# DLRM tower on eight cores: a fifth looked-up chunk, row numbers spread by TensorE, longer idle steps between gathers, and first-layer parts in two rounds

## The chip, the cores and the metric

The kernel runs on all 8 cores of one Trainium2 chip. Each core takes 256 of the 2048 samples, and the cores don't talk to each other. The metric is device time in microseconds (us) of the slowest core.

## The reference

Forty embedding tables are looked up, every pair of the 40 vectors goes through a bilinear form with a 32x32 matrix of its own, and the 780 numbers, with 16 dense ones, go through three layers:

```python
e = jnp.stack([tbl_0[ids[:, 0]], ..., tbl_39[ids[:, 39]]], axis=1)   # 2048 x 40 x 32
z = jnp.einsum('bke,kef,bkf->bk', e[:, I, :], W, e[:, J, :])         # all 780 pairs i < j
h = jnp.concatenate([z, dense_ctx], axis=1)                          # 2048 x 796
h = jnp.maximum(h @ W_top1 + b_top1, 0.0)                            # 512
h = jnp.maximum(h @ W_top2 + b_top2, 0.0)                            # 256
y = h @ W_top3
```

Tables have 1000, 1250, 12500 or 125000 rows. Everything is float32.

## The kernel before, in words

**Chunks.** The 40 fields are packed in 10 chunks of 4. A chunk is one tile `et[:, c, :]` of 128 partitions (4 fields x 32) by 256 samples. A chunk comes about in one of two ways.

*Looked up (hot), chunks 0, 1, 3, 5.* The 16 fields have small tables, which lie whole in SBUF (`hot_rows`), cut in blocks of 128 rows. For a block, VectorE compares the row numbers of the samples (`hot_ids`, int16, the same in all 128 partitions) with the partition's own row number (`compare`, L580). That gives a one-hot matrix of 128x1024. For some steps (`ON_ACT`) ScalarE makes it in two instructions instead (`distance` L514, `compare` L520). TensorE multiplies the block with it in 4 column tiles, that is 8 matmul records, since float32 runs as two passes (`look_up`, L653). There are 36 such steps: 8, 8, 10 and 10. ScalarE then takes the sum to `et` (`take`, L528). The row numbers are loaded by SyncE with a DMA that repeats them in all partitions (`load_ids`, L426), 256 KB a chunk.

*Gathered (cold), chunks 2, 4, 6, 7, 8, 9.* VectorE adds the table's start to the row numbers (`find`, L585). GpSimd issues 8 indirect DMAs per chunk (L484), 48 in all. From the eleventh on, each follows an add of 128 columns that does nothing but take time (L483). VectorE transposes the landed rows to `et` (`turn`, L592).

**Sets.** The pairs are done in 25 sets of two groups. For set k TensorE runs `transform(k)` (16 matmul records, L680, or partly L676), which fills two of the three PSUM slots `t_ps`. VectorE multiplies each group with the other chunk (`products`, L604, two per set, 128x1024). TensorE then sums the products of the set before with a 0/1 matrix to `z_ps` (`sum_products`, L697 for 512 columns or L703 for 256). `transform(k)` waits until VectorE has made the first product of set k-1. A new chunk is first needed at set 0 (chunks 0, 1), 1, 2, 4, 6, 9, 12, 16 and 20 (chunks 2 to 9).

**Order.** `work()` writes out one list, `PLAN`, and every engine walks through it, taking its own steps. First come the `find`s and the 16 lookups of chunks 0 and 1. Then each set follows: the one-hots of the lookups beside it, the `turn` of a chunk, the transform and the products, the sums of the set before, the lookups beside it (`LOOKUPS_BESIDE`: 6, 4, 2, 3, 3, 2 for sets 0 to 5), and then the parts.

**Parts.** The first dense layer (7 blocks of 128 rows by 4 column blocks m) is not left to the end. `PART_AT` says after which set a block is multiplied (`part`, L720; two matmul records for each). A round of parts goes over all m through one PSUM bank (`aux_ps`), and ScalarE takes it out once for each m (`take`, L528). There were three rounds: one block for each m after sets 6 to 9, two after sets 11 to 16, two after sets 19 to 22. GpSimd adds the rounds up (L494). `await_bank` makes TensorE wait until the bank's last content is taken. The lookups use the same bank.

**Loads.** SyncE issues the first loads at once (row numbers and rows of the hot chunks, the pair matrices of sets 0 to 5). It then waits until chunk 4 is gathered, and issues the rest as a second burst: pair matrices (`load_w`), W_top1 and so on.

**Start.** TensorE runs 9 warm-up matmuls of 128x256 (18 records, L733) on zeros while the loads are on their way.

Of the kernel before, what the change touches and what calls it, by code (L numbers as in the profile page):

```python
# [29 lines left out]
HOT_AT = (0, 1, 3, 5)  # L30
# [129 lines left out]
WARM_UPS = 9  # L160
# [4 lines left out]
PART_AT = (((6,), (7,), (8,), (9,)),  # L165
           ((11, 11), (12, 12), (13, 14), (15, 16)),
# [21 lines left out]
LOOKUPS_BESIDE = (6, 4, 2, 3, 3, 2)  # L188
# [63 lines left out]
IDLE_COLUMNS = 128  # L252
# [54 lines left out]
def lay_out_core(inputs, core):  # L307
# [6 lines left out]
    return {"hot_ids": np.ascontiguousarray(low_halves),  # L314
# [4 lines left out]
def dlrm_tower_kernel(nc, x, out):  # L319
# [3 lines left out]
    with ctx:  # L323
# [146 lines left out]
        def _(pool):  # L470
            nc.gpsimd.memset(idle[:, :, :], 0.0).then_inc(idled, 1)
            for c in range(COLD):

                pool.wait_ge(rows_known, c + 1)
                for j in range(BLOCKS):
                    i = c * BLOCKS + j
                    if FREE_GATHERS <= i < PACED_BY_LOOKUPS:
# [93 lines left out]
        def _(dve):  # L571
            def compare(j):
                c, k = HOT_STEPS[j]
                if not any(HOT_STEPS[x][0] == c and not ON_ACT[x] for x in range(j)):
# [19 lines left out]
            def products(g):  # L594
# [207 lines left out]
```

## Time and profile before

| what | us |
|---|---|
| three timed runs, median | 118.29 |
| three timed runs, range | 117.97 to 119.92 |
| the profiled execution, its own time | 117.41 |
| its span on the slowest core (core 5) | 115.8 |
| spans of the 8 cores in it | 107.9 to 115.8 |
| busy on core 5: TensorE / VectorE / ScalarE / GpSimd | 102.4 / 81.6 / 35.8 / 73.4 |

The span goes from a core's first to its last instruction; the profiled execution's time is 1.6 us more than the longest span. T0 in the text is the start of the first transform (L676), on which all 25 sets hang.

### The profile page before, as it was taken

To read this page: it belongs to the slowest core of one execution; us is meant where nothing else is said; L and a number is where in the kernel's file an instruction comes from. 1 tells how busy PE (TensorE), PEld (TensorE's weight loads), DVE (VectorE), ACT (ScalarE), POOL (GpSimd) and SP (SyncE) were. 2 spreads that over 40 slices of the span, in tenths; PEclk is the share of its full clock that TensorE was granted. 3 is DMA by queue.
4 is the path that set the end of the run, shared out by engine and by line. 5 is a ranking of instruction groups with operands and counts; after the bars stand their busy time and mean duration, and the time that the engine had idled before them with its cause. 6 is when DMAs were issued, how large, how long until landed. Compare 5 with 4: busy or idle time off the path is not lost.

```text
span 115.8 us, 2811 instructions; the slowest of 8 cores (107.9 to 115.8 us)
## 1 busy us (share of the span) xinstructions
PE 102.4 (88%) x1054; PEld 54.5 (47%) x1054; DVE 81.6 (71%) x93; ACT 35.8 (31%) x51; POOL 73.4 (63%) x99
## 2 busy tenths in 40 slices
PE   4968994989989997999989978998879999899991
PEld 3745752425544443443444434543426555445860
DVE  0339995198999985696997579588889877763510
ACT  4039954940479980210220110101021101101510
POOL 1377447898898988898888988889880222200000
PEclk9999999999999999999999999999999999999998
DMA  1999999401048999971100000000000000000000
GB/s 22 142 325 168 270 286 269 141 10 16 11 128 236 301 289 307 329 229 23 11 11 13 10 11 11 17 10 7 11 6 6 0 0 0 6 0 0 3 6 0
DMA packets 5189, 10.53 MB, mean 91 GB/s; under 512 B 1832, under 2 KB 2744, under 8 KB 5048
## 3 DMA queue, kind: packets, MB, share of 16 engines
q1 hardware_dynamic: 3464, 9.53, 29.1%
q0 software_dynamic: 1536, 0.79, 4.5%
q8 instruction: 9, 0.15, 0.5%
q10 hardware_dynamic: 176, 0.03, 0.2%
q14 instruction: 4, 0.03, 0.1%
HBM read 10.35 MB, written 0.00 MB: 89 GB/s over the span
## 4 chain that ended last, share of the span: by engine, by line
PE 73%; DVE 9%; issue 5%; DMA 5%; ACT 4%; SPq 0%; DVEq 0%; ACTq 0%
PE t_ps L680 23%; PE aux_ps L653 13%; PE z_ps L697 8%; DVE prod L604 7%; PE aux_ps L720 7%; PE z_ps L703 6%; DMA hot_ids_sb<-in_hot_ids 5%; PE t_ps L676 5%; PE t_ps L653 4%; PE t_ps L772 3%; PE t_ps L727 3%; ACT onehot L514 2%; ACT onehot L520 2%; DVE onehot L580 1%; PE aux_ps L727 1%
## 5 line engine op out<-in xcount | busy, mean ns | idle before, releaser
L604 DVE TENSOR_TENSOR prod<-t_ps,et 128x1024 f32<-128x1024 f32 x50 | 58.9, 1219 | 19.1 <-PE t_ps L680 17.6
L484 POOL DMA_INDIRECT rows<-in_tables,row_of x48 | 47.6, 993 | 14.5 <-issue 8.1
L680 PE MATMUL t_ps<-et,w 32*128 32x256 f32 x360 | 26.5, 402 | 3.5 <-DVE prod L604 2.9
L680 PEld LDWEIGHTS t_ps<-et,w 32*128 32x128 f32 x360 | 16.5, 184 | 14.3 <-issue 14.1
L580 DVE TENSOR_SCALAR onehot<-hot_ids_sb,numbers_sb 128x1024 f32<-128x1024 int16 (+1 forms) x25 | 17.8, 774 | 3.2 <-DMA hot_ids_sb<-in_hot_ids 3.2
L483 POOL TENSOR_TENSOR idle_to<-idle 128x128 f32<-128x128 f32 x38 | 19.5, 513 | 0.7
L653 PE MATMUL aux_ps<-onehot,hot_rows 128*32 128x256 f32 x212 | 17.5, 382 | 2.0 <-issue 0.8
L697 PE MATMUL z_ps<-prod,pick_sb 128*32 128x512 f32 x128 | 17.4, 603 | 0.0
L514 ACT ACTIVATE onehot<-hot_ids_sb,numbers_sb 128x1024 f32<-128x1024 int16 x11 | 12.5, 1141 | 5.4 <-DMA hot_ids_sb<-in_hot_ids 4.6
L653 PEld LDWEIGHTS aux_ps<-onehot,hot_rows 128*32 128x32 f32 x212 | 8.3, 109 | 11.1 <-issue 8.6
L720 PE MATMUL aux_ps<-z,w_sb 128*128 128x256 f32 x40 | 12.4, 415 | 0.0
L494 POOL TENSOR_TENSOR h_part<-h_part 128x256 f32<-128x256 f32 x8 | 5.7, 726 | 10.3 <-ACT h_part L528 10.3
L520 ACT ACTIVATE onehot<-onehot 128x1024 f32<-128x1024 f32 x11 | 11.6, 1058 | 0.9
L528 ACT ACTIVATE h_part<-aux_ps 128x256 f32<-128x256 f32 x8 | 3.1, 384 | 27.4 <-PE aux_ps L720 27.4
L720 PEld LDWEIGHTS aux_ps<-z,w_sb 128*128 128x128 f32 x40 | 6.4, 188 | 10.3 <-issue 10.0
L703 PE MATMUL z_ps<-prod,pick_sb 128*32 128x256 f32 x144 | 9.8, 386 | 0.0
L733 PE MATMUL t_ps<-z 128*128 128x256 f32 x18 | 6.2, 518 | 1.6 <-DVE z L611 1.6
L676 PE MATMUL t_ps<-et,w 64*128 64x256 f32 x40 | 5.7, 401 | 2.1 <-issue 1.6
L534 ACT ACTIVATE z<-z_ps 128x256 f32<-128x256 f32 (+1 forms) x5 | 2.3, 470 | 16.0 <-PE z_ps L703 9.1
L733 PEld LDWEIGHTS t_ps<-z 128*128 128x128 f32 x18 | 4.8, 273 | 2.6 <-issue 1.6
L703 PEld LDWEIGHTS z_ps<-prod,pick_sb 128*32 128x32 f32 x144 | 3.7, 109 | 4.7 <-issue 3.3
L653 PE MATMUL t_ps<-onehot,hot_rows 128*32 128x256 f32 x64 | 4.4, 382 | 1.4 <-DVE onehot L580 1.4
(30 smaller groups left out, 37.9 us busy)
## 6 DMA issues: line engine op xcount, KB each, us to landing
w_sb<-in_w SPq DMA_DIRECT2D x1, 1536.0 KB
hot_rows<-in_hot SPq DMA_DIRECT2D x2, 640.0 KB
hot_ids_sb<-in_hot_ids SPq DMA_DIRECT2D x4, 256.0 KB, 6.0
hot_rows<-in_hot SPq DMA_DIRECT2D x2, 512.0 KB
rows<-in_tables,row_of POOLq DMA_INDIRECT x48
w<-in_pairs SPq DMA_DIRECT2D x1, 704.0 KB
w<-in_pairs SPq DMA_DIRECT2D x2, 320.0 KB
w<-in_pairs SPq DMA_DIRECT2D x1, 576.0 KB
```

The lines of the kernel that those rows point to most:

```text
L483: nc.gpsimd.tensor_tensor(idle_to[:, i - PACED_BY_LOOKUPS], idle[:, 0], idle[:, 1], ALU.add)
L484: nc.gpsimd.indirect_dma_start(rows[:, c, j, :], None, x["tables"], bass.IndirectOffsetOnAxis(ap=row_of[:, c, j:j + 1], axis=0),).then_inc ...
L514: nc.scalar.activation(to, hot_ids[:, c], ACT.Abs, bias=numbers[:, ROW_NUMBERS + k:ROW_NUMBERS + k + 1],).then_inc(distance_made, 1)
L520: nc.scalar.activation(to, to, ACT.Relu, bias=1.0, scale=-1.0).then_inc(onehot_made_act, 1)
L580: nc.vector.tensor_scalar(onehot[:, j % ONEHOT_SLOTS, first:PER, :], hot_ids[:, c, first:PER, :], numbers[:, k:k + 1], None, ALU.is_equal) ...
L604: nc.vector.tensor_tensor(prod[:, g % PROD_SLOTS].rearrange("p (b h) n -> p b (h n)", h=size), t_ps[g % T_SLOTS][:, :, :].rearrange("p b ( ...
L653: last = nc.tensor.matmul(bank_of(("look", c))[s * DIM:(s + 1) * DIM, 0:TB], hot_rows[:, j, s, :], onehot[:, j % ONEHOT_SLOTS, s, :], star ...
L676: last = nc.tensor.matmul(to, w[from_, at + n // 2, :], et[from_, chunk[1] + n // 2, :], start=True, stop=True, tile_position=(from_.start ...
L680: last = nc.tensor.matmul(to, w[from_, at, :], et[from_, chunk[1], :], start=True, stop=True, tile_position=(n * DIM, 0))
L697: last = nc.tensor.matmul(z_ps[tile * DIM:(tile + 1) * DIM, :], pick[:, SLOT[g], :], prod[:, g % PROD_SLOTS, 2 * v:2 * v + 2, :], start=(g ...
L703: last = nc.tensor.matmul(z_ps[u * DIM:(u + 1) * DIM, 0:TB], pick[:, SLOT[g], :], prod[:, g % PROD_SLOTS, u, :], start=(g == FIRST_OF[run] ...
L720: last = nc.tensor.matmul(aux_ps[:, 0:TB], w1[:, t, m * P:(m + 1) * P], z[:, t, :], start=(t == blocks[0]), stop=(t == blocks[-1]))
```

## The change

The diff, cut to its core:

```diff
-HOT_AT = (0, 1, 3, 5)
+HOT_AT = (0, 1, 3, 5, 7)
+SPREAD = 2
-ON_ACT = [j in (4, 8, 13, 17, 20, 24, 27, 29, 31, 33, 35) ...]
+ON_ACT = [j in (4, 8, 13, 17, 20, 24, 27, 29, 31, 33, 35, 37, 39, 41, 43, 45) ...]
-WARM_UPS = 9
+WARM_UPS = (3, 3)
-PART_AT = (((6,), (7,), (8,), (9,)),
-           ((11, 11), (12, 12), (13, 14), (15, 16)),
+PART_AT = (((12, 12, 13), (13, 14, 14), (15, 15, 16), (16, 17, 17)),
            ((19, 19), (20, 20), (21, 21), (22, 22)))
-LOOKUPS_BESIDE = (6, 4, 2, 3, 3, 2)
+LOOKUPS_BESIDE = (6, 4, 2, 3, 3, 2, 2, 2, 1, 2, 2, 1)
-    plan = [("find", n) for n in range(COLD)]
+    plan = []
...
+        if j == FIRST_LOOKUPS - 1:
+            plan += [("find", n) for n in range(2, COLD)]
-IDLE_COLUMNS = 128
+IDLE_SLOTS = 10
+IDLE_COLUMNS = 352
 sync:
             sp.dma_start(cold_ids[:, :, :], x["cold_ids"]).then_inc(cold_ids_loaded, 16)
+            sp.wait_ge(cleared, 1)
+            sp.dma_start(first_ids[0:P:DIM, :, :], x["first_ids"]).then_inc(first_ids_loaded, 16)
             for h in range(2):
-                load_ids(h)
                 load_rows(h)
...
             sp.dma_start(w1[:, 0:EARLY_BLOCKS, :], ...)      # EARLY_BLOCKS: 1 before, 3 after
             sp.dma_start(b1[:, :], x["b1"]).then_inc(w1_loaded[0], 16)
+            load_ids(4)
+            load_rows(4)
             load_w(4)
 scalar, ahead of its steps of the plan:
+            act.wait_ge(ids_spread, 1)
+            for s in range(2, PER):
+                nc.scalar.activation(hot_ids[:, 0, s, :], spread_bank(0, s), ACT.Copy)...
+            act.wait_ge(ids_spread, 2)
+            for n in range(2):
+                nc.scalar.activation(hot_ids[:, 1, 2 * n:2 * n + 2, :], t_ps[1 + n][:, :, 0:TB], ACT.Copy)...
 vector:
-                dve.wait_ge(t_ready, g + 1)
+                    dve.wait_ge(t_ready, g + 2)          # only where g is even
+            nc.vector.memset(first_ids[:, :, :], 0).then_inc(cleared, 1)
             nc.vector.memset(z[:, 0, :], 0.0).then_inc(warm_up_made, 1)
+            nc.vector.memset(ones[:, :], 1.0).then_inc(ones_made, 1)
...
+            find(0)
+            dve.wait_ge(first_ids_loaded, 16)
+            nc.vector.tensor_copy(first_ids_f[:, :, :], first_ids[:, :, :]).then_inc(first_ids_cast, 1)
+            find(1)
+            dve.wait_ge(ids_spread, 1)
+            nc.vector.tensor_copy(hot_ids[:, 0, 0:2, :], t_ps[0][:, :, 0:TB]).then_inc(spread_taken_dve, 1)
 tensor:
-                pe.wait_ge(prod_made, g + 1)
+                if g % 2 or g >= NG - 2:
+                    pe.wait_ge(prod_made, g + 1)
+            def warm_up(times, to):
+                for _ in range(times):
+                    nc.tensor.matmul(to[:, 0:TB], z[:, 0, 0:P], z[:, 0, :], start=True, stop=True)
+            def spread_ids(h):
+                for s in range(PER):
+                    rows_of = slice(s * DIM, (s + 1) * DIM)
+                    last = nc.tensor.matmul(spread_bank(h, s), ones[rows_of, :],
+                                            first_ids_f[rows_of, h, :], start=True, stop=True,
+                                            tile_position=(s * DIM, 0))
+                last.then_inc(ids_spread, 1)
+            warm_up(WARM_UPS[0], aux_ps)
+            pe.wait_ge(ones_made, 1)
+            pe.wait_ge(first_ids_cast, 1)
+            for h in range(SPREAD):
+                spread_ids(h)
+            pe.wait_ge(spread_taken_dve, 1)
+            warm_up(WARM_UPS[1], t_ps[0][:, 1, :])
```

In words: chunk 7 is looked up, not gathered (10 more lookups, beside sets 6 to 11; 8 gathers fewer). The row numbers of chunks 0 and 1 come as 4 lines in 4 partitions, each the first of 32 rows of which the others are zero. A matmul with ones over those 32 rows puts the line into all 128 partitions of PSUM, and VectorE and ScalarE copy it to `hot_ids`. The idle add has 352 columns. The two first rounds of parts become one of three blocks for each m, after sets 12 to 17. VectorE waits for both groups of a transform at once, and TensorE no longer waits ahead of the first sum of a set. The `find`s of the later chunks come after the first 16 lookups.

## Rows read from the trace of the kernel before

**Rows 1.** Cores view, span and granted clock of two cores.
```profile
core 1: 107.9 us, clock 1.000
...
core 5: 115.8 us, clock 0.996
```

**Rows 2.** Chain that ended last, core 5: start us, us, what.
```profile
1.52 6.01 DMA hot_ids_sb<-in_hot_ids
...
7.62 1.43 DVE onehot L580 x2
...
17.79 1.64 issue
19.43 1.13 PE t_ps L676 x8
```

**Rows 3.** Timeline of core 5, first 8 us: start, us, engine, line, operation.
```profile
1.06 0.39 SPq L440 DMA_DIRECT2D cold_ids_sb<-in_cold_ids  x1
...
1.19 0.27 DVE L611 MEMSET z<- 128x256 f32 x1 [1.19 <-PEq L787]
...
1.60 6.16 PE L733 MATMUL t_ps<-z 128*128 128x256 f32 x18 [1.60 <-DVE z L611]
...
3.49 0.90 DVE L585 TENSOR_SCALAR row_of<-cold_ids_sb,numbers_sb 128x8 int32<-128x8 int32 x6 [2.03 <-DMA numbers_sb<-const_numbers]
```

**Rows 4.** Timeline of core 1, first lookups and first transform.
```profile
9.33 3.66 PE L653 MATMUL t_ps<-onehot,hot_rows 128*32 128x256 f32 x64 [0.77 <-DVE onehot L580]
...
17.09 1.13 PE L676 MATMUL t_ps<-et,w 64*128 64x256 f32 x8 [0.65 <-ACT et L528]
```

**Rows 5.** Windows of core 0: stretch, us, busy and count per engine, PEclk, DMA, GB/s.
```profile
12.00:14.00 2.00, 1.83 (x20) 1.05 (x24) 2.00 (x4) 1.18 (x2) 0.00 (x0) 0.50 1.06 364
...
16.00:18.00 2.00, 2.00 (x44) 1.26 (x40) 1.89 (x3) 1.91 (x3) 1.70 (x2) 1.00 0.95 340
```

**Rows 6.** TensorE's timeline on core 5: lookups of sets 0 and 5, transforms of sets 6, 12, 18.
```profile
21.13 5.33 PE L653 MATMUL aux_ps<-onehot,hot_rows 128*32 128x256 f32 x48
...
45.35 0.63 PE L653 MATMUL aux_ps<-onehot,hot_rows 128*32 128x256 f32 x6 [0.84 <-issue]
45.91 1.15 PE L680 MATMUL t_ps<-et,w 32*128 32x256 f32 x16
...
63.45 1.15 PE L680 MATMUL t_ps<-et,w 32*128 32x256 f32 x16
...
82.68 1.15 PE L680 MATMUL t_ps<-et,w 32*128 32x256 f32 x16 [0.43 <-DVE prod L604]
```

**Rows 7.** Chain of core 5: a sum of products, and four part matmuls.
```profile
47.06 0.99 PE z_ps L697 x8
...
62.45 1.06 PE aux_ps L720 x4
```

**Rows 8.** TensorE's timeline on core 1: the six lookups beside set 0.
```profile
18.80 2.80 PE L653 MATMUL aux_ps<-onehot,hot_rows 128*32 128x256 f32 x48
```

**Rows 9.** Groups by form, core 5: busy us, mean ns of one, idle before.
```profile
L604 DVE TENSOR_TENSOR prod<-t_ps,et 128x1024 f32<-128x1024 f32 x50 | 58.9, 1219 | 19.1 <-PE t_ps L680 17.6 <-issue 1.3 <-DVE et L592 0.2
...
L528 ACT ACTIVATE h_part<-aux_ps,b_sb 128x256 f32<-128x256 f32 x4 | 1.9, 475 | 9.8 <-issue 9.8
```

**Rows 10.** Timeline of core 1: the last chunk's transpose, at set 20.
```profile
82.08 0.45 DVE L592 STREAM_TRANSPOSE et<-rows 128x256 f32<-128x256 f32 x1 [1.98 <-DMA rows<-in_tables,row_of]
```

**Rows 11.** GpSimd's adds on core 1: duration min/median/max in ns, first and last start.
```profile
L483 POOL TENSOR_TENSOR idle_to<-idle x38: 459/466/897, 18.2 to 79.0; 128x128 f32<-128x128 f32 x38
...
L494 POOL TENSOR_TENSOR h_part<-h_part x8: 713/722/740, 80.6 to 91.1; 128x256 f32<-128x256 f32 x8
```

**Rows 12.** Timeline of core 1 around 36.5 us, VectorE and GpSimd.
```profile
36.47 1.03 DVE L580 TENSOR_SCALAR onehot<-hot_ids_sb,numbers_sb 128x1024 f32<-128x1024 int16 x1
...
37.01 0.80 POOL L483 TENSOR_TENSOR idle_to<-idle 128x128 f32<-128x128 f32 x1
```

**Rows 13.** SyncE's timeline on core 5: the second burst of loads begins.
```profile
32.16 0.33 SPq L436 DMA_DIRECT2D w<-in_pairs  x1
```

More of the change, by code:

```diff
@@ L47 @@
 BLOCKS_BEFORE = [sum(ROW_BLOCKS[:c]) for c in range(HOT + 1)]
+SPREAD = 2
 HOT_STEPS = [(c, k) for c in range(HOT) for k in range(ROW_BLOCKS[c])]
-ON_ACT = [j in (4, 8, 13, 17, 20, 24, 27, 29, 31, 33, 35) for j in range(len(HOT_STEPS))]
+ON_ACT = [j in (4, 8, 13, 17, 20, 24, 27, 29, 31, 33, 35, 37, 39, 41, 43, 45) for j in range(len(HOT_STEPS))]
 ROW_NUMBERS = max(ROW_BLOCKS)
@@ L313, in lay_out_core @@
     low_halves = np.ascontiguousarray(ids[:, list(HOT_FIELDS)].T).astype(np.int32).view(np.int16)[:, ::2]
-    return {"hot_ids": np.ascontiguousarray(low_halves),
+    first = ids[:, list(HOT_FIELDS[:SPREAD * PER])].T.reshape(SPREAD, PER, TB).transpose(1, 0, 2)
+    return {"first_ids": np.ascontiguousarray(first),
+            "hot_ids": np.ascontiguousarray(low_halves[SPREAD * PER:]),
             "cold_ids": np.ascontiguousarray(cold_ids).reshape(P, COLD, BLOCKS),
@@ L336, in dlrm_tower_kernel @@
         numbers = sb("numbers_sb", [P, 2 * ROW_NUMBERS + COLD])
+        first_ids = sb("first_ids_sb", [P, SPREAD, TB], INT32)
+        first_ids_f = sb("first_ids_f", [P, SPREAD, TB])
+        ones = sb("ones", [P, P])
         cold_ids = sb("cold_ids_sb", [P, COLD, BLOCKS], INT32)
@@ L355, in dlrm_tower_kernel @@
         idle = sb("idle", [P, 2, IDLE_COLUMNS])
-        idle_to = sb("idle_to", [P, COLD * BLOCKS - PACED_BY_LOOKUPS, IDLE_COLUMNS])
+        idle_to = sb("idle_to", [P, IDLE_SLOTS, IDLE_COLUMNS])
         t_ps = [pb(f"t_ps{s}", [P, 2, BANK]) for s in range(T_SLOTS)]
@@ L364, in dlrm_tower_kernel @@
         numbers_loaded = sem("numbers_loaded")
+        cleared = sem("cleared")
+        ones_made = sem("ones_made")
+        first_ids_loaded = sem("first_ids_loaded")
+        first_ids_cast = sem("first_ids_cast")
+        ids_spread = sem("ids_spread")
+        spread_taken_act = sem("spread_taken_act")
+        spread_taken_dve = sem("spread_taken_dve")
         cold_ids_loaded = sem("cold_ids_loaded")
@@ L479, in _ @@
                     elif i >= PACED_BY_LOOKUPS:
-                        if i == PACED_BY_LOOKUPS:
-                            pool.wait_ge(idled, 1)
-                        nc.gpsimd.tensor_tensor(idle_to[:, i - PACED_BY_LOOKUPS], idle[:, 0], idle[:, 1], ALU.add)
+                        n = i - PACED_BY_LOOKUPS
+                        if n % IDLE_SLOTS == 0:
+                            pool.wait_ge(idled, n + 1)
+                        nc.gpsimd.tensor_tensor(idle_to[:, n % IDLE_SLOTS], idle[:, 0], idle[:, 1],
+                                                ALU.add).then_inc(idled, 1)
                     nc.gpsimd.indirect_dma_start(
@@ L574, in compare @@
                 if not any(HOT_STEPS[x][0] == c and not ON_ACT[x] for x in range(j)):
-                    dve.wait_ge(hot_ids_loaded[c], 16)
+                    if c < SPREAD:
+                        dve.wait_ge(spread_taken_dve, 1)
+                        dve.wait_ge(spread_taken_act, 2 + 2 * c)
+                    else:
+                        dve.wait_ge(hot_ids_loaded[c], 16)
                 if j >= ONEHOT_SLOTS:
```

18 lines of the change are left out of this document (14 added, 4 removed).

## The prediction

> **What bounds the kernel now.** I read the cores view first. Core 5 takes 115.8 us and core 1 107.9 [rows 1], so the slowest core holds nearly 8 us that another doesn't spend on the same work. The chain of core 5 shows the first part of it: nothing but the row numbers' load until 7.5 us, the first one-hot at 7.62, then lookups, a pause of 1.64 us and the first transform, T0, at 19.43 [rows 2]. On core 1 T0 is 17.09, with a pause of 0.65 [rows 4]. After T0 core 5 takes 96.4 us (115.8 - 19.43) and core 1 90.8. TensorE's timeline shows where: the 48 records of six lookups took 5.33 us on core 5 [rows 6] and 2.80 on core 1 [rows 8], and set 5 has another pause of 0.84 [rows 6]. In both, nothing that the profile shows was waited for. So there is a start bound by a load, then sets bound by TensorE, and on top pauses of some 3.3 us that strike one core and not another.
>
> Of a set: the transform costs 1.08 (1.15 less the overlap with what follows), the sum of products 0.99 and four part matmuls 1.06 [rows 7]; a lookup is 2.80 / 6 = 0.47 [rows 8]. Where TensorE has only transform and sum, VectorE's products set the pace: 0.43 idle [rows 6] + 1.08 + 0.99 + about 0.1 = 2.6. Two lookups, or two blocks of a part, beside a set are therefore no longer hidden.
>
> **The change part by part.** I sum on core 5's profiled execution.
>
> *The start.* The 6.01 us load [rows 2] goes. In its place: a clear of 128x512, by the clear of 256 columns in 0.27 [rows 3] about 0.54, so done at 1.75; the issue at about 1.85; landing after what the small loads took (issued 1.06, VectorE free to use them at 3.49 [rows 3], so at most 2.4), at 4.0 to 4.3; a cast (0.4, between the clear's rate and the compare's 0.7 for 1024 columns [rows 2]) to 4.6; 8 spreading records of 0.06 to 0.12, with fill, to about 5.8; copies of 0.6 on VectorE and two of nearly 0.4 on ScalarE, to 6.6. So compare 0 begins at about 6.7, not at 7.62. Cover on ScalarE: two more copies of 0.6 come before its first distance, and it had been waiting for lookups later, so 1.2 us late costs nothing; if that cover is thin, 0 to 0.5. TensorE: warm-ups 6 records at 6.16 / 18 = 0.34 [rows 3], the spreads, then 6 more records after VectorE's copy, 6.6 to 8.6. Then 16 lookups. On core 1 they began at 9.33 and the transform followed 7.76 us later [rows 4]; from 8.6 that gives 16.4, while VectorE's 13 compares of 0.68 from 6.7 end at 15.6 and the last lookup, the take and the wait add 1.1 to 1.4. I take T0 = 17.0 on every core: -2.4 on core 5, -0.1 on core 1. The `find`s behind the lookups delay nothing, since gather 17 is the first to need `find` 2.
>
> *Ten lookups beside sets 6 to 11, no parts there.* Before, set 6 starts at 45.91 and set 12 at 63.45 [rows 6]: 17.54. After: a set with two lookups takes 1.08 + 0.99 + 2 x 0.47 = 3.0; that is sets 6, 7, 10, and set 9, where VectorE has a transpose, a compare and two products, 3.3; set 8, whose transform has 64-row tiles (by the 1.13 of its first half [rows 4] and half of 1.08, 1.7), one lookup, 3.2; set 11, one lookup, 2.6. Sum 18.1: +0.6. VectorE carries 0.71 for a compare [rows 2] and two products of up to 1.22 [rows 9] in each, up to 3.1: a second bound at the same height. ScalarE's five steps lie beside it.
>
> *Parts of three blocks at sets 12 to 17.* Before, set 12 to 18 is 82.68 - 63.45 = 19.23 [rows 6]. After, each set has two blocks: 1.08 + 0.99 + 1.06 = 3.13, set 15 with 64-row tiles 3.75, set 12 stays at core 5's 3.82. New is that after sets 13 and 16 one m ends and the next begins in the same bank at once. TensorE then stands still through the last matmul's end (0.38), the take (0.475 [rows 9]) and two hand-overs of 0.1 to 0.15, less the 0.31 between two matmuls: 0.8 each. So 3.82 + 3.93 + 3.13 + 3.75 + 3.93 + 3.13 = 21.7: +2.5. One round fewer saves four takes and four adds, all beside TensorE: nothing.
>
> *The idle step.* 128 columns take 0.466 and 256 take 0.722 [rows 11], so 352 take 0.722 + 96 x 0.002 = 0.91, 0.45 more. Thirty steps of 1.6 + 0.45 take as long as the 38 of 1.6 before. On core 1 VectorE waited 1.98 us for the last chunk at set 20 [rows 10], of which TensorE lost 1.3; with sets 6 to 17 longer by 3 us that wait is gone there. Core 5 had none: 0.
>
> *What the longer step does to the compares.* A compare that meets an add takes 1.03, where two in a row took 1.43 [rows 2], and the add 0.80 [rows 12] instead of 0.47 [rows 11]: each waits for the other. With adds of 0.91 more compares meet one, and wait longer. There are 13 compares after T0. Bounds: 0, and half of them x 0.4 = 2.6; TensorE sees it only where VectorE is the pace, so +0.7. The Trainium skill, "SBUF — State Buffer", section Who interferes with whom, says that a VectorE instruction in a two-port mode and a GpSimd instruction lock each other out of a shared port for a whole instruction. The trace agrees, as both instructions of rows 12 are longer than their kind; what it could cost at most is rival 5.
>
> *The waits.* The first sum of a set needs a product for which the transform before it has already waited, and the two groups of a transform end together: 0 both ways (at most 0.05 a set).
>
> *The pauses.* Core 5's 2.5 at set 0 and 0.8 at set 5 are tied to no instruction of the change; core 1 has neither. The first burst of loads is 0.5 MB lighter, the second 0.9 MB heavier. Bounds: all stay, all go. I take half: -1.7.
>
> Sum: -2.4 + 0.6 + 2.5 + 0.7 - 1.7 = -0.3. Span 115.5; with the 1.6 us that the execution takes beyond its span, **117.1 us**. The profiled execution (117.41) stands 0.9 under the median of 118.29; the range takes that in.
>
> **The rivals.**
>
> 1. *The pauses go, and all cores look like core 1.* Core 1: 107.9 - 0.1 + 0.8 + 3.9 (sets 12 to 17, without core 5's slow ones) - 1.3 + 0.7 = 111.9, so 113.5. For it: core 1 shows neither pause. Against: each of the three runs was at 118 or more, so some core always has them.
> 2. *TensorE's clock is still low when the lookups begin* (slower). Nine warm-ups without a gap become three, a wait, the spreads, a wait, three. At a granted clock of 0.50 (1.2 GHz), core 0 did 20 records in 2 us, at 1.00 (2.4 GHz) 44 [rows 5]; there the clock fell after TensorE had stood idle until its lookups. If the 128 records of the first lookups all ran at 20 per 2 us they would take 12.8 us, 5 to 6 more than now: T0 = 22.5, and 122.5 us. It decides once the clock is low for more than half of them. For it: the gaps; against: they are under 1 us each.
> 3. *Chunk 7's rows land late.* They stand behind the pair matrices (448 KB), 768 KB of W_top1 and 256 KB of row numbers. The burst begins at about 32.2 [rows 13], 2112 KB at 340 GB/s [rows 5] are 6.4 us, and landing adds up to 2.4, so 41.0. On a core like core 1 the first such lookup comes at 18.80 + 6 sets and a half, about T0 + 24.3 = 41.3, so there is nothing in hand; core 5, with its pauses, has 2 us. A slower load costs core 1 what it slips, 1 to 2 us, which is within what core 5 has over it. 117 to 119.
> 4. *The spread path is no shorter than the load*, and T0 stays: 119.5.
> 5. *Every compare meets an add.* It then waits for half of 0.91 on average: 13 x 0.46 = 6.0, less the 0.7 counted, if VectorE were the pace throughout: up to 122.4. For it: rows 12; against: TensorE is the pace in most sets, and GpSimd spends half of its round on the gather, not on the add.
>
> **How the numbers follow.** Forecast (half of the pauses) 0.44, 115.6 to 119; rival 1, 0.28; rival 2, 0.10; rivals 3 and 4, 0.12; rival 5, 0.06. A measurement of this kernel tells about 2% from no change: 115.9 to 120.7. Faster has rival 1 and a little of the forecast, 0.33. Slower has rival 2, most of rival 5 and a little of 3 and 4, 0.17. Within 2%: 0.50. The range leaves out rivals 2 and 5 at their full size: 113.3 to 120.6.
>
> **What would show it right or wrong.** Right: T0 within 16.5 to 17.8 on all 8 cores; sets 6 to 11 at 18 us; TensorE idle for 0.8 us after sets 13 and 16 with ScalarE's take as its releaser; no wait for gathered rows at set 20; GpSimd's add at 0.91. Wrong: a granted clock under 1 in the first 10 us of lookups; VectorE waiting for row numbers at set 6; a transpose that waits at set 9; all spans within 1 us of one another (rival 1).

## The result, and the profile after

The changed kernel took 128.14 us (median of 4 runs, 127.65 to 129.37), the kernel before on the same chip 119.11 (117.97 to 123.05). The ratio is 1.086, 95% interval 1.072 to 1.101. Forecast were 117.1 and a range of 113.3 to 120.6.

The profiled execution took 127.65 us. Cores view of the kernel after, to be read beside [rows 1]:

```profile
core 0: 120.2 us, clock 1.000
core 1: 126.1 us, clock 0.973
...
core 4: 123.7 us, clock 0.968
core 5: 118.5 us, clock 0.999
...
core 7: 118.4 us, clock 0.999
```

Even the fastest core is slower than the slowest before. Since every set begins with a transform, the starts of the transforms in TensorE's timelines cut a core's time into stretches. For the slowest core of each profile (core 5 before, core 1 after), a core before that had no pauses, and what was predicted (us):

| stretch | before, core 5 | before, core 1 | predicted for core 5 | after, core 1 | after, all cores |
|---|---|---|---|---|---|
| to T0 | 19.43 | 17.09 | 17.0 | 18.79 | 17.4 to 19.7 |
| sets 0 to 5 | 26.48 | 22.20 | 24.8 to 25.5 | 23.99 | 24.0 to 24.8 |
| set 6 | 2.87 | 2.70 | 3.0 | 9.70 | 4.2 to 9.7 |
| sets 7 to 11 | 14.66 | 14.62 | 15.1 | 19.22 | 16.8 to 19.2 |
| sets 12 to 17 | 19.23 | 17.28 | 21.7 | 21.60 | 21.6 |
| sets 18 to 23 | 18.21 | 19.07 | 18.2 | 17.91 | 17.9 |
| the rest | 14.9 | 14.9 | 14.9 | 14.9 | 14.9 |

(In the predicted column sets 0 to 5 are 26.48 less 1.65 for half of the pauses, with up to the 0.7 for compares.) Set 6 alone took 6.8 us more than on core 5 before, and the next five sets 4.6 more.

*Set 6.* Timeline of core 1 after, around its looked-up chunk 7 (line 459 loads pair matrices and begins the second burst, 449 loads row numbers, 453 the rows, 625 is the compare, 708 a lookup):

```profile
37.28 0.33 SPq L459 DMA_DIRECT2D w<-in_pairs  x1
...
38.60 1.09 SPq L449 DMA_DIRECT2D hot_ids_sb<-in_hot_ids  x1
...
39.73 0.74 SPq L453 DMA_DIRECT2D hot_rows<-in_hot  x1
...
48.37 1.72 DVE L625 TENSOR_SCALAR onehot<-hot_ids_sb,numbers_sb 128x1024 f32<-128x1024 int16 x1 [4.60 <-DMA hot_ids_sb<-in_hot_ids]
...
50.62 1.94 PE L708 MATMUL aux_ps<-onehot,hot_rows 128*32 128x256 f32 x16 [5.66 <-DMA hot_rows<-in_hot]
```

The row numbers landed about 9.6 us after their issue, the rows 10.2 us after theirs, at 49.95, and TensorE stood still for 5.66 us. The burst itself began at 37.28, where the prediction had 32.2 from [rows 13]: SyncE first waits until chunk 4 is gathered, and six of its gathers now follow a longer idle step. On the 8 cores it began at 33.5 to 37.3 (mean 35.1), before the change at 30.2 to 35.7 (mean 32.5). Windows of core 1 (columns as in [rows 5]) show two more things:

```profile
42.00:44.00 2.00, 1.94 (x36) 1.10 (x31) 1.77 (x2) 0.39 (x1) 1.82 (x3) 1.00 1.06 314
44.00:46.00 2.00, 0.97 (x8) 0.06 (x4) 0.00 (x0) 0.00 (x0) 1.82 (x3) 1.00 0.94 103
46.00:48.00 2.00, 0.00 (x0) 0.00 (x0) 0.00 (x0) 0.00 (x0) 1.82 (x3) 1.00 0.95 225
...
52.00:54.00 2.00, 2.00 (x24) 1.22 (x16) 1.01 (x2) 1.92 (x2) 1.95 (x2) 0.50 0.97 311
54.00:56.00 2.00, 2.00 (x16) 0.40 (x12) 1.26 (x2) 1.99 (x2) 1.82 (x3) 0.50 0.99 292
```

From 44 to 48 us the DMA engines were busy for 94% of the time but moved 103 and 225 GB/s, not the 340 that the prediction used; from the burst's start to the landing of the rows it was 207 in the mean. And after TensorE had done nothing, the granted clock was 0.50 (1.2 GHz) until about 57 us: the next sum of products took 1.87 us in the chain for 0.99 [rows 7], and set 7 took 4.92.

*Compares.* Timelines of VectorE and, below, GpSimd on core 1 after:

```profile
55.88 1.22 DVE L649 TENSOR_TENSOR prod<-t_ps,et 128x1024 f32<-128x1024 f32 x1
57.01 1.80 DVE L625 TENSOR_SCALAR onehot<-hot_ids_sb,numbers_sb 128x1024 f32<-128x1024 int16 x1
...
61.62 1.63 DVE L625 TENSOR_SCALAR onehot<-hot_ids_sb,numbers_sb 128x1024 f32<-128x1024 int16 x1
...
66.06 1.63 DVE L625 TENSOR_SCALAR onehot<-hot_ids_sb,numbers_sb 128x1024 f32<-128x1024 int16 x1
```
```profile
57.32 0.94 POOL L510 TENSOR_TENSOR idle_to<-idle 128x352 f32<-128x352 f32 x1
...
61.75 0.95 POOL L510 TENSOR_TENSOR idle_to<-idle 128x352 f32<-128x352 f32 x1
...
66.17 0.96 POOL L510 TENSOR_TENSOR idle_to<-idle 128x352 f32<-128x352 f32 x1
```

A compare that meets an add of 352 columns takes 1.6 to 1.8 us where an undisturbed one takes 0.74. The two intervals lie almost on top of each other, and the add is no longer than its kind (median 0.946). So here VectorE alone waits, where in [rows 12] both were stretched.

*Change of bank.* TensorE's timeline of core 1 after, in set 13 (line 777 is a part, 569 ScalarE's take):

```profile
75.96 1.06 PE L754 MATMUL z_ps<-prod,pick_sb 128*32 128x512 f32 x8
76.96 0.70 PE L777 MATMUL aux_ps<-z,w_sb 128*128 128x256 f32 x2
78.48 0.67 PE L777 MATMUL aux_ps<-z,w_sb 128*128 128x256 f32 x2 [0.83 <-ACT h_part L569]
79.08 1.15 PE L735 MATMUL t_ps<-et,w 32*128 32x256 f32 x16
```

That is the predicted wait of 0.8, with ScalarE's take as its releaser, and once more in set 16.

*Start.* VectorE's timeline on core 1 after, which answers to [rows 2, 3]:

```profile
1.23 0.48 DVE L656 MEMSET first_ids_sb<- 128x512 int32 x1 [1.23 <-PEq L863]
...
5.27 0.43 DVE L664 CAST first_ids_f<-first_ids_sb 128x512 f32<-128x512 int32 x1 [1.79 <-DMA first_ids_sb<-in_first_ids]
...
6.68 0.69 DVE L668 CAST hot_ids_sb<-t_ps 128x512 int16<-128x512 f32 x1 [0.85 <-PE aux_ps L796]
7.55 2.84 DVE L625 TENSOR_SCALAR onehot<-hot_ids_sb,numbers_sb 128x1024 f32<-128x1024 int16 x4 [0.17 <-DVE hot_ids_sb L668]
```

The 8 KB landed at 5.2 and not at 4.0 to 4.3, so the first compare began at 7.55, against 7.62 on core 5 before. On the 8 cores the cast began at 4.7 to 5.3 and the first compare at 7.2 to 8.1. The first lookups ran at a granted clock of 1.00 on all of them, so rival 2 did not come; before the change cores 0 and 3 fell to 0.50 at about 11.7 us, and their T0 of 21.4 and 20.4 are the latest.

### The profile page after: what moved, and what is told of

Same layout as the page of the kernel before. It is cut to its first block, busy times and chain, and to the rows that moved or that the text cites. A ratio compares the mean times of both kernels' runs of the same rounds, so it can differ in the third digit from the quotient of the medians.

```text
span 126.1 us, 2976 instructions; the slowest of 8 cores (118.4 to 126.1 us)
## 1 busy us (share of the span) xinstructions
PE 106.6 (85%) x1144; PEld 57.5 (46%) x1144; DVE 92.0 (73%) x100; ACT 46.8 (37%) x62; POOL 75.7 (60%) x79
## 4 chain that ended last, share of the span: by engine, by line
PE 46%; issue 27%; DMA 8%; SPq 8%; DVE 8%; ACT 1%; DVEq 0%; ACTq 0%
PE t_ps L735 14%; PE aux_ps L777 9%; DMA hot_rows<-in_hot 8%; PE z_ps L754 7%; DVE prod L649 5%; PE z_ps L760 5%; PE t_ps L848 3%; PE aux_ps L708 3%; PE t_ps L731 3%; SPq L459 2%; PE t_ps L784 2%; SPq L449 2%; SPq L453 2%; DVE onehot L625 2%; PE aux_ps L784 1%
## 5 line engine op out<-in xcount | busy, mean ns | idle before, releaser
L649 DVE TENSOR_TENSOR prod<-t_ps,et 128x1024 f32<-128x1024 f32 x50 | 58.8, 1218 | 15.9 <-PE t_ps L735 15.6
L512 POOL DMA_INDIRECT rows<-in_tables,row_of x40 | 43.6, 1089 | 13.0 <-issue 6.3
L625 DVE TENSOR_SCALAR onehot<-hot_ids_sb,numbers_sb 128x1024 f32<-128x1024 int16 (+1 forms) x30 | 27.6, 968 | 4.8 <-DMA hot_ids_sb<-in_hot_ids 4.6
L510 POOL TENSOR_TENSOR idle_to<-idle 128x352 f32<-128x352 f32 x30 | 28.3, 945 | 0.6
L708 PE MATMUL aux_ps<-onehot,hot_rows 128*32 128x256 f32 x292 | 21.5, 398 | 6.6 <-DMA hot_rows<-in_hot 5.7
L735 PEld LDWEIGHTS t_ps<-et,w 32*128 32x128 f32 x360 | 17.0, 190 | 14.1 <-issue 13.7
L555 ACT ACTIVATE onehot<-hot_ids_sb,numbers_sb 128x1024 f32<-128x1024 int16 x16 | 18.2, 1138 | 5.8 <-DMA hot_ids_sb<-in_hot_ids 5.2
L708 PEld LDWEIGHTS aux_ps<-onehot,hot_rows 128*32 128x32 f32 x292 | 11.6, 114 | 18.4 <-issue 15.9
L754 PE MATMUL z_ps<-prod,pick_sb 128*32 128x512 f32 x128 | 18.2, 631 | 0.0
L561 ACT ACTIVATE onehot<-onehot 128x1024 f32<-128x1024 f32 x16 | 16.9, 1058 | 1.4
L522 POOL TENSOR_TENSOR h_part<-h_part 128x256 f32<-128x256 f32 x4 | 2.9, 726 | 19.8 <-ACT h_part L569 19.8
L760 PEld LDWEIGHTS z_ps<-prod,pick_sb 128*32 128x32 f32 x144 | 3.7, 109 | 4.7 <-issue 3.3
L754 PEld LDWEIGHTS z_ps<-prod,pick_sb 128*32 128x32 f32 x128 | 2.9, 109 | 5.6 <-issue 5.6
L731 PEld LDWEIGHTS t_ps<-et,w 64*128 64x128 f32 x40 | 3.7, 186 | 3.4 <-issue 3.4
```

The lines of the kernel that those rows point to most:

```text
L510: nc.gpsimd.tensor_tensor(idle_to[:, n % IDLE_SLOTS], idle[:, 0], idle[:, 1], ALU.add).then_inc(idled, 1)
L512: nc.gpsimd.indirect_dma_start(rows[:, c, j, :], None, x["tables"], bass.IndirectOffsetOnAxis(ap=row_of[:, c, j:j + 1], axis=0),).then_inc ...
L555: nc.scalar.activation(to, hot_ids[:, c], ACT.Abs, bias=numbers[:, ROW_NUMBERS + k:ROW_NUMBERS + k + 1],).then_inc(distance_made, 1)
L561: nc.scalar.activation(to, to, ACT.Relu, bias=1.0, scale=-1.0).then_inc(onehot_made_act, 1)
L625: nc.vector.tensor_scalar(onehot[:, j % ONEHOT_SLOTS, first:PER, :], hot_ids[:, c, first:PER, :], numbers[:, k:k + 1], None, ALU.is_equal) ...
L649: nc.vector.tensor_tensor(prod[:, g % PROD_SLOTS].rearrange("p (b h) n -> p b (h n)", h=size), t_ps[g % T_SLOTS][:, :, :].rearrange("p b ( ...
```

## The experiments

Four theories of the loss were put up at first: L, chunk 7's late loads; C, adds that stretch compares; A, ten more lookups and the changes of bank; S, the new start as a gain. What the first four runs left over led to a fifth, G, on the gathers themselves. Each kernel is compared with the kernel before on its own chip.

**e1_rows_early** is the changed kernel with chunk 7's loads at the end of the first burst:

```diff
             load_w(2)
+            load_ids(4)
+            load_rows(4)
             sp.wait_ge(gathered[1], 16 * BLOCKS)
...
-            load_ids(4)
-            load_rows(4)
             load_w(4)
```

> Changed kernel, but the row numbers and rows of chunk 7 are loaded at the end of the first burst instead of in the middle of the second. Theory L (late loads): set 6 falls from 4.2 to 9.7 us to about 3 on every core, the clock no longer falls there, and the slowest core gains 4 to 6 us, so 122 to 124 us. Theory C (long adds stretch the compares) and theory A (ten lookups and bank changes cost TensorE) expect the wait at set 6 to be covered by other waits: within 1 us of 128.

Measured: 123.12 us, ratio 1.043 (1.018 to 1.068), 5 us under the changed kernel. Set 6 took 3.34 us on seven cores and 3.92 on one. But sets 9 and 10 took up to 6.9 and 4.6, and on six cores the granted clock fell to 0.50 there. VectorE's timeline of core 1 says why:

```profile
53.66 1.16 DVE L625 TENSOR_SCALAR onehot<-hot_ids_sb,numbers_sb 128x1024 f32<-128x1024 int16 x1
57.63 0.45 DVE L637 STREAM_TRANSPOSE et<-rows 128x256 f32<-128x256 f32 x1 [2.81 <-DMA rows<-in_tables,row_of]
58.25 2.36 DVE L649 TENSOR_TENSOR prod<-t_ps,et 128x1024 f32<-128x1024 f32 x2 [0.17 <-DVE et L637]
```

With the wide add the gathered chunk 6 is late at set 9. In the changed kernel the stall at set 6 had mostly hidden this. L holds, since the time lies in its 122 to 124, and C has a second part: the wide add also delays gathers.

**e2_idle_128** is the changed kernel with the add of before, **e3_rows_early_idle_128** has both edits.

```diff
-IDLE_COLUMNS = 352
+IDLE_COLUMNS = 128
```

> Changed kernel with adds of 128 columns. Theory C: compares that meet an add come down from 1.4 to 2.2 us to 1.0 at most, sets 1, 2, 3, 9 and 10 lose 3 to 4 us together. Gathers are also done sooner, so the second burst starts some 2.7 us sooner and the wait at set 6 shrinks by as much: 121 to 123 us in all. Theory L alone: only the 2.7 us at set 6, 125 us. Theory A: no change, 128.

> Both edits. If L and C are the whole of it: 118 us, or 1 us under before, less what the ten lookups cost. If A is real as well, sets 6 to 17 are still some 3 us longer than before: 117 to 119. If this is still above 124, something else in the change costs the time.

Measured: 123.5 us, ratio 1.044 (1.022 to 1.066), and 121.59, ratio 1.029 (1.006 to 1.052). Both are above what was expected (121 to 123, and 117 to 119). Each edit alone gives back 5 us, both together 6.5, so they overlap. The late chunk 6 is one reason. The other is that in e2 the second burst began at 30.9 to 33.9 us (mean 32.2, for 35.1 after), and set 6 took 3.5 to 6.5 us for 4.2 to 9.7: the narrow add alone mends part of the late load. In e3, sets 9 and 10 took 3.5 to 3.9 and 3.0 to 3.2. On its undisturbed cores what stays above before is A, at most. Its slowest core, core 1, had pauses again, with 7.68 us at set 0.

**e4_start_alone** is the kernel before with the new start, the late `find`s and the new waits only.

```diff
-HOT_AT = (0, 1, 3, 5, 7)
+HOT_AT = (0, 1, 3, 5)
...
-PART_AT = (((12, 12, 13), (13, 14, 14), (15, 15, 16), (16, 17, 17)),
+PART_AT = (((6,), (7,), (8,), (9,)),
+           ((11, 11), (12, 12), (13, 14), (15, 16)),
...
-LOOKUPS_BESIDE = (6, 4, 2, 3, 3, 2, 2, 2, 1, 2, 2, 1)
+LOOKUPS_BESIDE = (6, 4, 2, 3, 3, 2)
...
-IDLE_COLUMNS = 352
+IDLE_COLUMNS = 128
...
```

> The kernel before with only the new start (row numbers of chunks 0 and 1 spread by TensorE, warm-ups 3 and 3, the finds behind, the waits of the changed kernel), four looked-up chunks, adds of 128 columns, three rounds of parts. Theory S (the start itself is a gain): T0 of 17.4 to 19.7 on all cores where before had 17.1 to 21.4, spans of 109 to 113, 114 to 116 us. If the start is the cause of the loss: above 119.

Measured: 118.89 us, ratio 1.014 (0.995 to 1.033): S falls, the start gains nothing that can be measured in the time. T0 came at 17.2 to 20.0 (mean 18.6, for 19.3 before). Cores 4 to 7 took 108.5 to 110.1 us, but cores 0, 1 and 3 took 114.0 to 116.8. On those three, products began 0.5 to 1.3 us later after their transform than on the others, until the last gather.

**e5_rounds_moved** is e3 with no change of bank inside a set. The blocks also lie otherwise: 2, 1, 2, 1, 2, 1 and 3 after sets 12 to 18, where every one of sets 12 to 17 had two.

```diff
-PART_AT = (((12, 12, 13), (13, 14, 14), (15, 15, 16), (16, 17, 17)),
+PART_AT = (((12, 12, 13), (14, 14, 15), (16, 16, 17), (18, 18, 18)),
```

> Kernel e3_rows_early_idle_128 (121.59 us), with the first round of parts at sets (12,12,13), (14,14,15), (16,16,17), (18,18,18), so that no set ends one part's bank and begins the next. Theory B (a set in which the bank changes costs 1.06 us more, 4.2 for 3.13, because TensorE waits for the bank to be taken): sets 13 and 16 take 3.15, set 18 takes 2.68 + 3 x 0.22 = 3.35, the whole 12 parts are the same, so 2.1 us less, 119.5 us. Rival (the sets are bound by something that moves on to the next set, or the added fills of bank at set 18 cost as much): no set changes sum, 121.6.

Measured: 121.3 us (120.2 to 129.76; before 118.67). On the sets B holds: sets 12 to 17 took 18.2 us for 21.6, set 18 took 3.6 for 2.7, so 2.5 us less on every core whose products weren't late. Of this 2.1 is two bank changes (4.20 less 3.13 each); the other 0.4 comes from the new layout, since a set with one block took 2.70, hardly more than one with none (2.68). TensorE's timeline of core 3, set 13:

```profile
64.63 1.06 PE L754 MATMUL z_ps<-prod,pick_sb 128*32 128x512 f32 x8
65.63 0.70 PE L777 MATMUL aux_ps<-z,w_sb 128*128 128x256 f32 x2
66.26 1.15 PE L735 MATMUL t_ps<-et,w 32*128 32x256 f32 x16
```

Yet the time hardly moved. Cores 0 to 3 took 111.6 to 113.4 us, and core 7 took 120.2: its sets 0 to 5 lasted 25.9 us and its sets 7 to 11 18.8, on core 3 22.5 and 15.9. The slowest core was set by something else.

**e6_plain_loads** looks for that in the kernel before. Which table rows are used is left out.

```diff
-                    nc.gpsimd.indirect_dma_start(
-                        rows[:, c, j, :], None, x["tables"],
-                        bass.IndirectOffsetOnAxis(ap=row_of[:, c, j:j + 1], axis=0),
+                    nc.gpsimd.dma_start(
+                        rows[:, c, j, :], x["tables"][(c * BLOCKS + j) * P:(c * BLOCKS + j + 1) * P],
                     ).then_inc(gathered[c], 16)
```

> The kernel before the change, with its 48 gathers replaced by plain loads of 128 consecutive table rows each, from GpSimd too and with the same waits and idle adds: which rows are used is left out. Theory G (on some cores of every run the products start 0.5 to 1.3 us after the transform is done, and this comes from the gathers that GpSimd issues): no core has late products, all spans lie within 3 us, about 107 to 109 us, and the time falls by 6 us or more to 110 to 113, of which 1.0 is the gather wait at set 20. Rival H (the late products come from something else on the core): one core or more is still 4 us longer than the median, and the time falls by the wait at set 20 alone, about 1 us.

Measured: 112.49 us, ratio 0.946 (0.940 to 0.953). No core had late products. Sets 0 to 5 took 22.2 us on six cores, where before four cores had 23.4 to 26.5. Lines of the two others (core 0's timeline, and a window of core 1, columns as in [rows 5]):

```profile
39.41 0.55 POOL L484 DMA_DIRECT2D rows<-in_tables  x1
...
44.67 0.63 PE L652 MATMUL aux_ps<-onehot,hot_rows 128*32 128x256 f32 x6 [1.11 <-issue]
```
```profile
18.10:21.50 3.40, 3.40 (x24) 1.83 (x26) 2.28 (x3) 3.31 (x4) 3.36 (x6) 0.50 0.77 274
```

Core 0 had 1.7 us more at set 5, with the same kind of pause there as core 5 in [rows 6]; core 1 had 1.6 more at set 0, which ran at a granted clock of 0.50 after TensorE had waited 2.1 us ahead of T0.

G holds for most of it: late products and the long pause at set 0 of the slowest core come with the gathers, and this is larger than anything the change was expected to win. A sign of the same: in 37 of the 38 executions of the kernel before that were taken beside e1 to e12, the slowest core was the same one on a chip (core 1, 7, 5 and 3 on four chips), 0.5 to 16.5 us behind the second slowest; in the five of e6 it was five different ones. G doesn't hold for the pause at set 5, nor for a set 0 at the low clock. Its 3 us between spans weren't reached either (107.1 to 112.5), as T0 still came at 17.6 to 21.3. And e6 changes more than one thing: a plain load occupies GpSimd for 0.55 us, a gather for 0.96, and it reads one block, not 128 rows. The rest between two plain loads was 0.42 us, shorter than between gathers (0.64), so it isn't a short rest by itself that holds the engines.

**e7_waits_back** is e3 with the waits of before.

```diff
-                    dve.wait_ge(t_ready, g + 2)
+                dve.wait_ge(t_ready, g + 1)
-                if g % 2 or g >= NG - 2:
-                    pe.wait_ge(prod_made, g + 1)
+                pe.wait_ge(prod_made, g + 1)
```

> Kernel e3_rows_early_idle_128 (121.59 us), with the waits of before: VectorE waits for each transform of a set by itself, TensorE for each of the products. Theory W0 (the prediction's: the new waits cost and give nothing): the same within 1%, products 1.24 us after the set's first transform as now. Rival W1 (one wait for both transforms holds the first product back): products start 0.3 to 0.6 us sooner after the transform, sets bound by VectorE lose 0.3 each, and the time falls 1 to 3 us.

Measured: 122.02 us, ratio 1.029 (1.019 to 1.039), the same ratio as e3's. On cores without late products the sets lie within 0.06 us of e3's: W0.

**e8_start_idle_32** is e4 with a shorter add.

```diff
-IDLE_COLUMNS = 128
+IDLE_COLUMNS = 32
```

> Kernel e4_start_alone (118.89 us; four looked-up chunks, 48 gathers) with idle steps of 32 columns. Theory I (what the idle step buys is nothing here; each of the 38 is about 0.2 us shorter, so the last gathers land about 8 us sooner): set 20 takes 3.13 us instead of 4.1, no compare meets an add for longer than 0.1 us, and the time falls by 1.0 to 1.5 us to 117.5. Rival (the sooner gathers meet the second burst of loads, and more products are late while GpSimd issues without a break): sets 6 to 12 grow by 0.3 or more each on some core, and the time rises to 120 or more.

Measured: 163.91 us (before 118.67). The rival has the direction, but not the size (44 us over its 120) nor the place: the loss lies in sets 0 to 5 on three of the four cores. Cores 0 to 3 took 107.6 to 110.6, cores 4 to 7 144.3 to 161.1. It was so in all six executions (cores 4 to 7 at 144 to 163 us), while the kernel before took 117.3 to 120.5 in seven on this chip. Timelines of core 7 show TensorE with GpSimd, and then VectorE:

```profile
40.49 0.20 PEld L759 LDWEIGHTS z_ps<-prod,pick_sb 128*32 128x32 f32 x3 [1.29 <-issue]
...
40.63 0.96 POOL L511 DMA_INDIRECT rows<-in_tables,row_of  x1 [0.16 <-issue]
41.61 0.26 POOL L509 TENSOR_TENSOR idle_to<-idle 128x32 f32<-128x32 f32 x1
41.96 0.13 PEld L759 LDWEIGHTS z_ps<-prod,pick_sb 128*32 128x32 f32 x1 [1.27 <-issue]
...
42.03 0.96 POOL L511 DMA_INDIRECT rows<-in_tables,row_of  x1 [0.16 <-issue]
...
42.72 0.13 PEld L759 LDWEIGHTS z_ps<-prod,pick_sb 128*32 128x32 f32 x1 [0.63 <-issue]
...
43.43 0.96 POOL L511 DMA_INDIRECT rows<-in_tables,row_of  x1 [0.16 <-issue]
...
44.17 0.13 PEld L759 LDWEIGHTS z_ps<-prod,pick_sb 128*32 128x32 f32 x1 [1.33 <-issue]
```
```profile
74.97 2.35 DVE L648 TENSOR_TENSOR prod<-t_ps,et 128x1024 f32<-128x1024 f32 x2 [47.94 <-issue]
```

TensorE starts something every 0.73 or 1.47 us, VectorE nothing for 48 us, while GpSimd goes on at a steady 1.40 us a gather. The last gather starts at 72.7 us, and both engines are back two us later. So on these cores the gathers hold back the other engines, and with the shorter rest far more than before.

**e9_paced_by_products** and **e10_paced_by_transforms** are the kernel before without any adds; a wait paces the gathers.

```diff
-                        if i == PACED_BY_LOOKUPS:
-                            pool.wait_ge(idled, 1)
-                        nc.gpsimd.tensor_tensor(idle_to[:, i - PACED_BY_LOOKUPS], idle[:, 0], idle[:, 1], ALU.add)
+                        pool.wait_ge(prod_made, i - PACED_BY_LOOKUPS + 1)      # e10: t_ready
```

> The kernel before the change, with its 38 idle adds replaced by waits: gather i from the 10th on waits for product i - 9 of VectorE. Theory G (what costs on the slowest core is gathers that follow each other closely; while one runs, instructions of the other engines are held on some cores): GpSimd then rests 0.5 us or more between gathers, no two lie closer than one product (1.3 us), no add meets a compare, so the pauses at set 0 go and the slowest core falls towards the 112.5 us of the plain loads: 113 to 116. Rival K (each gather now starts exactly when a product ends, and holds the next product's start each time): sets 1 to 19 grow by 0.3 to 0.6 us each on the held cores, 122 or more, and not less than 119 on the others.

> The same, but gather i waits for transform i - 9 of TensorE, so that it starts together with a product and not behind it. Theory G: as the kernel paced by products, 113 to 116, since the gather (0.96 us) runs beside the product (1.0 to 1.3 us) that is already issued. Rival K (a gather that starts together with a product's release holds this product for its own 0.96 us): every product of a held core is 0.9 us late, 125 or more.

Measured: 130.1 us (before 119.53) and 121.81, ratio 1.024 (1.015 to 1.034). e9 lies past K's 122, though not in K's way (a little at every set; and cores 0 to 3 stayed under K's 119, at 108.6 to 114.1), and e10 between its two expectations. Product and transform come in twos, so the gathers did too: about half of them began 0.27 to 0.32 us after the one before had ended, the others after up to 3.6 us. In e10 cores 0 to 3 took 106.5 to 112.1 us, some of them less than any core before, and cores 4 to 7 115.4 to 120.3, with products 0.6 to 1.5 us late at every second or third set. In e9 cores 4 to 7 had products up to 3.0 us late at every second to fourth set, and chunk 6 was late at set 9 on the others. As many gathers in about the same time, with some rests shorter and some longer, cost more on these cores. That fits a hold that depends on the shortest rest and not on the mean, but the two runs don't show it apart from the other thing they change, the moment at which a gather starts.

**e11_changed_plain_loads** is e5 with e6's edit.

> Kernel e5_rounds_moved (the change with early rows, idle steps of 128 and its first round moved) with its 40 gathers replaced by plain loads, as e6_plain_loads has them on the kernel before (112.49 us). Which rows are used is left out. Theory A (with late loads, long adds and bank changes mended, the ten added lookups still cost TensorE more than the shorter parts give back): 115 to 116 us, 3 us above e6_plain_loads, with sets 6 to 11 at 19.1 for 17.3 us. Rival (the rest of the difference is from the gathers too): 112 to 113 us, within 1% of e6_plain_loads.

Measured: 115.17 us, ratio 0.969 (0.960 to 0.977), 2.4% above e6: A holds. Sets 6 to 11 took 19.1 us on seven cores and 19.3 on one, and sets 6 to 23 together 56.1 for 52.4 in e6.

**e12_idle_224** is e5 with an add of 224 columns.

```diff
-IDLE_COLUMNS = 128
+IDLE_COLUMNS = 224
```

> Kernel e5_rounds_moved (121.3 us: the change with early rows, 128 columns and its first round moved) with idle steps of 224 columns, so that GpSimd rests about 0.83 us between two gathers instead of 0.65 (1.12 with 352). Theory G+C (the rest between gathers sets how long held cores wait, the width sets how much a compare that meets an add is stretched): set 0 takes 4.43 to 4.6 on at least seven cores, a compare that meets an add takes 1.1 to 1.2 us (0.93 with 128, 1.47 with 352), the undisturbed cores gain 1 us and the slowest core loses 3: 118 to 119, level with the kernel before. Rival (the hold needs a rest above 1 us to go away): the slowest core is 5 us above the median as with 128 columns, and the time is 122.

Measured: 118.19 us (12 runs), ratio 1.000 (0.994 to 1.006), as expected. A compare that met an add took 1.04 us in the mean, a little under the 1.1 to 1.2 expected. Set 0 took 4.43 to 4.6 us on seven cores and 6.05 on the eighth, core 1, which ran at a granted clock of 0.50 there, as core 1 of e6 did. The spans were 112.4 to 116.7 us: 114.4 and more on cores 0 to 3, whose T0 came up to 3 us later, and at most 112.9 on the others. The mended change is level with the kernel before; none of the kernels that compute the reference beats it.

## Why the prediction was wrong

The steps that failed worst are the load of chunk 7's rows, for which the sum had no term, and the compares that meet a longer add, which it priced at 0.7 us. Undoing the first alone gives back 5.0 us (e1), undoing the longer add alone 4.6 (e2), both together 6.5 of the 9.0 us lost. In detail:

- *Start.* Forecast: T0 at 17.0 on every core. It came at 17.4 to 19.7 (mean 18.5; before 17.1 to 21.4, mean 19.3). Compare 0 began at 7.6 in the mean for 6.7, since the 8 KB landed 0.4 to 1 us late; the other 0.6 us lies between compare 0 and T0, where on core 1 the 16 lookups ended 1.8 us behind the 13th compare. So the gain was 0.9 us where 2.3 was forecast in the mean, between the forecast and rival 4. e4 gives no gain in time.
- *Ten lookups beside sets 6 to 11.* Forecast +0.6, 18.1 us in all. With its loads in time it is 19.1 (e11) to 19.4 (the median cores of e3 and e5): +1.5 to +1.9. Set 6 takes 3.5, not 3.0, and set 9 3.5, not 3.3. "ScalarE's five steps lie beside it" was part of the miss: in e11 TensorE waits 0.34 us in set 6 for ScalarE's one-hot.
- *Parts of three blocks.* Forecast 21.7 us for sets 12 to 17, found 21.6 on all cores, with 0.83 for each change of bank (0.8 forecast). The mechanism is right, but so close a sum is luck: set 12 took 3.2 for 3.82, since core 5's slow one didn't come back, and sets 13 and 16 took 4.20 for 3.93 each. e5 showed that 2.5 of it could have been saved by another order.
- *Rival 3 (chunk 7's rows land late)* is the step that failed worst. It named the wait, and its arithmetic even gave nothing in hand, but it was priced as a slip of 1 to 2 us within what core 5 has over core 1, and the sum had it at nothing. It cost 6.8 us at set 6, and the low clock after it up to 1.6 at set 7 (4.92 for e1's 3.3). The rows were forecast to land at 41.0 us and landed at 49.95 on core 1. Of these 8.9 us, 5.1 are the burst's later start, at 37.28 for 32.16. That start was read from the kernel before, although the same change lengthens six idle steps ahead of it, by 0.45 each as the prediction itself has it. From gather 9 to gather 15 (counted from 0) core 1 took 13.4 us after and core 5 took 10.2 before; the rest of the 5.1 are slower gathers ahead of these and a later landing. The other 3.8 are the transfer: 12.7 us from the burst's start to the landing (10.7 to 13.7 on the seven cores where it is on record) for the 8.8 that 340 GB/s and 2.4 us gave. TensorE needed the rows at 44.96, not at 41.3, so that 5.0 us were left. e1 puts the late load at 5.0 us of the kernel's time; in e2 the burst began 3.0 us sooner in the mean.
- *Longer step, compares.* Forecast +0.7, bounds 0 and 2.6, and rival 5 up to 6.0 with a chance of 0.06. Over all 8 cores, 67 of 240 compares met an add; they took 1.47 us in the mean (at most 2.22) for 0.74: 0.73 x 67 / 8 = 6.1 us a core. That is rival 5's price of 6.0, but by luck: rival 5 had 13 compares wait 0.46 each, and here 8.4 of them waited 0.73 each. The count was wrong as well: 13 is what VectorE compares ahead of T0, and after it there are 17. Of it TensorE saw 1.5 to 2.3 in sets 0 to 5 (24.0 to 24.8 after, 22.5 in e3), and more in sets 9 and 10. "Waits for half of the add" was wrong: a compare behind an add waits for nearly all of it. The Trainium skill, "SBUF — State Buffer", section Who interferes with whom, says that of VectorE in a two-port mode and GpSimd whoever issues first has the shared ports for its whole instruction. The trace agrees as to the length: an add (0.95) and then a compare (0.74) make 1.69, and 1.63 is seen. It doesn't bear out the order, since in the three pairs shown the compare's record starts first, by 0.1 to 0.3 us, and yet it is the compare that waits. The few above 2 us are longer than one add and one compare.
- *Idle step, gathers.* "No gather wait at set 20" was right. That the wait would move to set 9 (listed under what would show the forecast wrong) was not priced; e1 shows it.
- *Pauses.* Forecast: half go. With 352 columns set 0 took 4.4 to 4.6 us on all 8 cores, and set 5 took 3.1, so after T0 nearly all went, as rival 1 had it; ahead of T0 core 3 still had one of 1.63. The prediction called them "tied to no instruction of the change". Those of set 0 are tied to the gathers (e6), and they went with the wide add. The one of set 5 isn't: it came with plain loads too (e6), and in e8 on cores 0, 2 and 3, which weren't held. What makes it stays open. So the term was larger than forecast, and it was still outweighed.
- *Waits*: 0 forecast, none found in the time (e7).

The sum for the slowest core, before to after: -0.6 start, -2.5 sets 0 to 5 (pauses less compares), +6.8 set 6, +4.6 sets 7 to 11, +2.4 sets 12 to 17, -0.3 after: +10.3, from 115.8 to 126.1.

## What to carry to other kernels

Carry each changed term to every place where it acts. Here the longer idle step was priced at the last gathers and at the compares, but the second burst of loads waits for gathers too, and its start was left where it had been. Price a load by what a whole burst moved, not by the rate of one window. When a margin is worked out as nothing, the late side belongs at full size into the range. An instruction that only takes time has three prices: whom it locks out, what it delays behind it, and what its rest spares the others; measure all of them before choosing its width.

## What the runs showed of the hardware

- GpSimd's gathers hold back the other engines of some cores, and less so with a longer rest between two (a gather is 0.96 us; the runs with different rests were partly on different chips). Rest 0.44 us (32 columns): four of 8 cores 35 to 52 us longer, VectorE without an instruction for 48 us. Rest 0.64 (128): sets 0 to 5 at 23.4 to 26.5 us on three of 8 cores before and at 23.5 to 25.9 on three in e5, mostly 22.2 to 22.5 elsewhere. Rest 0.85 (224) and 1.12 (352, 16 cores of two runs): no core held at set 0, but with 224 some products of cores 0 to 3 were still 0.5 us late. Plain loads from the same engine, 0.42 us apart: no late products at all.
- Which cores it strikes goes with the chip: cores 0 to 3 in e2 to e4 and in e12, cores 4 to 7 in e5 and e7 to e10. In the kernel before, the slowest core was the same in 7 of 7, 6 of 7, 7 of 7 and 17 of 17 executions on four chips. The cause of the hold stays open: in e8 TensorE's starts, 0.73 us apart, keep no step with the gathers, 1.40 apart, so it isn't simply a lock for the length of a gather. Nor do the runs tell the gather's instruction from the traffic of its 128 rows.
- A set 0 of 6.0 to 6.1 us is something else: on one core each of before, e1, e2, e4, e5, e6 and e12 the granted clock fell to 0.50 at 18.1 to 21.9 us, after TensorE had waited 1.7 to 2.7 us ahead of T0. Set 0 then took 1.6 us more, with gathers and without (e6).
- Compares (VectorE, int16 to float32, 128x1024) by what GpSimd did meanwhile, means over 8 cores: a gather alone 0.73 to 0.74 us in every kernel; an add of 128 columns 0.87 to 0.93, of 224 1.04, of 352 1.47.
- A load of 256 KB repeated in all partitions landed 9.6 us after its issue. It stood behind 1.2 MB of the same burst; in these 9.6 us the DMA engines were 90% busy and moved 212 GB/s, and at the slowest, from 44 to 46 us, 94% busy at 103 GB/s.
